# Centring the first tile ahead of its queries, and three fp32r passes for the gate layer and the first expert, in a cross-attention and mixture-of-experts kernel

## The edit

At the front, the first tile is only centred (its mean subtracted) before its transposes; the root of its variance is spread over the partitions by one product with ones, copied to `root_first`, and multiplied into both halves of the queries on VectorE, with the bias added on ScalarE. Two unit pairs now share banks side by side, units wait for the fourth product, the first scores wait per unit, the second tile is normalised behind the low parts of the units, and the high part of batch 1's context moves from VectorE to ScalarE. Later, the weights of the gate layer (`g1`) and of the first expert's first layer (`z`) are split into high and low parts during batches 11 to 15, the transposed tokens are split too, and both layers run in three fp32r passes in place of one fp32 product.

```diff
@@ -76,7 +76,7 @@
 
 
 UNITS = [(first, count, half, k, None) for first, count in ((0, 2), (2, 5)) for half in range(2) for k in range(2)]
-UNIT_BANKS = (2, 6, 4, 0, 6, 4, 2, 6)
+UNIT_BANKS = (4, 6, 4, 6, 6, 4, 2, 6)
 LATE_UNITS, LATE_FROM = 8, 7
 UNITS += [(LATE_FROM, B - LATE_FROM, half, k, v) for half in range(2) for k in range(2) for v in range(2)]
 LATE_BANKS = (4, 0, 4, 2, 4, 0, 4, 2)
...
@@ -526,6 +549,9 @@
                 if s + 2 < B:
                     context_low(s + 2)
                 context_rows_low(s)
+                if s == 14:
+                    pool.wait_ge(z_high_done, 1)
+                    pool.tensor_tensor(z_low[:, 0], z_raw[:, 0], z_high[0][:], ALU.subtract).then_inc(z_low_done, 1)
                 if s == 3:
                     pool.wait_ge(masks_set, 2)
                     pool.tensor_copy(head_rows_r[:], head_rows[:]).then_inc(rows_set, 1)
...
@@ -570,8 +596,8 @@
 
             def tokens_copy(t):
                 act.wait_ge(x_tr, TT + t + 1)
-                act.activation(xt_first[:, t], banks[:, XT_BANKS[t], 0:IT * TR].rearrange("p (k r) -> p k r", k=IT), ACT.Copy)\
-                    .then_inc(x_copied, 1)
+                act.activation(xt_parts[:, 0, t], banks[:, XT_BANKS[t], 0:IT * TR].rearrange("p (k r) -> p k r", k=IT), ACT.Copy)\
+                    .then_inc(xt_high, 1)
 
             def exp(b, half):
                 act.wait_ge(max_done, 2 * b + half + 1)
...
@@ -609,26 +635,40 @@
                 act.activation(root_rep[:], banks[:, ROOT_BANK, 0:TOK], ACT.Copy).then_inc(root_done, 1)
 
             def unit_high(u):
-                act.wait_ge(qt_mm, u + 1)
+                act.wait_ge(qt_mm, max(u + 1, 4))
+                if u in (2, 3):
+                    act.wait_ge(qt_low, u - 1)
                 act.activation(unit_place(u, 0), unit_out(u), ACT.Copy).then_inc(qt_high, 1)
 
             def queries_act(t):
                 act.wait_ge(q_mm, 2 * t + 2)
                 for m in range(2):
                     act.activation(q_pairs[:, 1, BT * t:BT * t + BT, m], queries_of(t, 1), ACT.Identity,
-                                   bias=bq_rows[:, m:m + 1], scale=pair_rows[:, m:m + 1]).then_inc(q_act, 1)
+                                   bias=bq_rows[:, 1, m:m + 1], scale=pair_rows[:, m:m + 1]).then_inc(q_act, 1)
+
+            def second_context_high():
+                act.wait_ge(*ct_arrived(1))
+                act.wait_ge(pad_set, 1)
+                act.activation(ct_of(1)[:, 0], ct_raw_of(1), ACT.Copy).then_inc(ct_second_high, 1)
 
             act.dma_start(x_sb[:, 1], x[:, 1]).then_inc(x_loaded[1], 16)
             act.dma_start(small_sb[:], small).then_inc(small_loaded, 16)
             act.wait_ge(x_tr, 1)
             act.activation(xt_first[:, 0], front_tokens(0), ACT.Copy).then_inc(xt_act, 1)
-            act.wait_ge(bq_set, 1)
-            queries_act(0)
+            act.wait_ge(root_first_mm, 1)
+            act.activation(root_first[:], banks[:, FIRST_ROOT_BANK, 0:TR], ACT.Copy).then_inc(root_first_done, 1)
+            act.wait_ge(bq_set, 2)
+            for n in range(4):
+                half, m = divmod(n, 2)
+                act.wait_ge(q_scaled, n + 1)
+                act.activation(q_pairs[:, half, 0:BT, m], q_pairs[:, half, 0:BT, m], ACT.Identity, bias=bq_rows[:, half, m:m + 1])\
+                    .then_inc(q_act, 1)
             first_context_high()
             unit_high(0)
             unit_high(1)
             unit_high(2)
             unit_high(3)
+            second_context_high()
             context_rows_high(0)
             exp(0, 0)
             unit_high(4)
...
@@ -664,6 +704,12 @@
                     act.wait_ge(wo_step, 1)
                     act.activation(wo_sb[:, :, C], wo_sum[:], ACT.Copy, scale=1.0 / C).then_inc(wo_step, 1)
                     act.activation(wo_neg[:], wo_sum[:], ACT.Copy, scale=-1.0 / C).then_inc(wo_step, 1)
+                if s in (13, 14):
+                    act.wait_ge(z_loaded, 16 * FIRST)
+                    act.activation(z_high[s - 13][:], z_raw[:, s - 13], ACT.Copy).then_inc(z_high_done, 1)
+                if s == 11:
+                    act.wait_ge(g1_loaded, 16)
+                    act.activation(g1_high[:], g1_raw[:], ACT.Copy).then_inc(g1_high_done, 1)
                 if s == 12:
                     act.wait_ge(x_aggr, TT)
                     act.activation(x_neg[:], x_mean[:, :, 0], ACT.Copy, scale=-1.0).then_inc(x_negated, 1)
...
@@ -831,27 +877,34 @@
             dve.wait_ge(x_loaded[0], 16)
             statistics(x_sb, 0)
             aggregate(mean_var, 1, tiles=(0,))
+            dve.tensor_scalar(x_cent[:, 0, :], x_sb[:, 0, :], mean_var[:, 0, 0:1], None, ALU.subtract).then_inc(norm_done, 1)
             first_guess(slice(0, 1))
             cubic(slice(0, 1))
             newton(slice(0, 1))
-            normalised(0)
+            dve.tensor_scalar(root_diag[:, 0], ident[0:TR, 0:TR], root[:, 0:1], None, ALU.mult).then_inc(diag_first, 1)
+            dve.wait_ge(small_loaded, 16)
+            dve.wait_ge(pairs_set, 1)
+            for half in range(2):
+                dve.tensor_scalar(bq_rows[:, half], pair_rows[:], bq_sb[:, half:half + 1], None, ALU.mult).then_inc(bq_set, 1)
+            dve.wait_ge(root_first_done, 1)
+            for half in range(2):
+                dve.wait_ge(q_mm, half + 1)
+                for m in range(2):
+                    dve.scalar_tensor_tensor(out=q_pairs[:, half, 0:BT, m], in0=queries_of(0, half), scalar=pair_rows[:, m:m + 1],
+                                             in1=root_first[:].rearrange("p (b t) -> p b t", t=NT), op0=ALU.mult, op1=ALU.mult)\
+                        .then_inc(q_scaled, 1)
             dve.wait_ge(x_loaded[1], 16)
             statistics(x_sb, 1)
-            dve.wait_ge(small_loaded, 16)
-            dve.wait_ge(pairs_set, 1)
-            dve.tensor_scalar(bq_rows[:], pair_rows[:], bq_sb[:, 1:2], None, ALU.mult).then_inc(bq_set, 1)
             aggregate(mean_var, 2, tiles=(1,))
             first_guess(slice(1, 2))
             cubic(slice(1, 2))
-            queries_dve(0)
-            newton(slice(1, 2))
-            normalised(1)
             dve.wait_ge(ct_loaded[0], 16)
             dve.wait_ge(pad_set, 1)
             dve.tensor_copy(ct_of(0)[:, 0, 0], ct_raw[:, 0, 0]).then_inc(ct_first_dve, 1)
             for u in range(4):
                 unit_low(u)
-            context_high(1)
+            newton(slice(1, 2))
+            normalised(1)
             dve.wait_ge(x_tr, 2)
             dve.tensor_copy(xt_first[:, 1], front_tokens(1)).then_inc(xt_dve, 1)
             row_max(0, 0)
@@ -891,6 +944,12 @@
                         statistics(x_sb, t)
                 if s == 11:
                     aggregate(x_mean, 2 * TT, x_aggr)
+                if s == 14:
+                    dve.wait_ge(g1_high_done, 1)
+                    dve.tensor_tensor(g1_low[:], g1_raw[:], g1_high[:], ALU.subtract).then_inc(g1_low_done, 1)
+                if s == 15:
+                    dve.wait_ge(z_high_done, 2)
+                    dve.tensor_tensor(z_low[:, 1], z_raw[:, 1], z_high[1][:], ALU.subtract).then_inc(z_low_done, 1)
                 if s == B:
 
                     dve.wait_ge(exp_done, 2 * B)
...
@@ -924,6 +983,10 @@
             dve.wait_ge(cent_done, TT)
             for t in range(TT):
                 statistics(x_cent, t)
+            for t in range(TT):
+                dve.wait_ge(xt_high, t + 1)
+                dve.tensor_tensor(xt_parts[:, 1, t], banks[:, XT_BANKS[t], 0:IT * TR].rearrange("p (k r) -> p k r", k=IT),
+                                  xt_parts[:, 0, t], ALU.subtract).then_inc(xt_low, 1)
             aggregate(mean_var, 3 * TT)
 
             def mean_out():
...
@@ -1136,15 +1201,13 @@
                 pe.wait_ge(ct_first_act, 1)
                 pe.wait_ge(ct_first_dve, 1)
                 for half in range(2):
-                    pe.wait_ge(qt_high, 2 * (half + 1))
-                    pass_of(0, half, 0, 0, True, False)
+                    pass_of(0, half, 0, 0, True, False, qt_high)
                 for half in range(2):
-                    pe.wait_ge(qt_low, 2 * (half + 1))
-                    pass_of(0, half, 1, 0, False, False)
-                token_transpose(1, norm_done, front_tokens)
+                    pass_of(0, half, 1, 0, False, False, qt_low)
                 pe.wait_ge(ct_low, 1)
                 for half in range(2):
                     pass_of(0, half, 0, 1, False, True).then_inc(sc_mm[half], 1)
+                token_transpose(1, norm_done, front_tokens)
 
             def scores(b, half):
                 if half == 0:
@@ -1218,6 +1281,9 @@
             pe.wait_ge(xt_act, 1)
             for half in range(2):
                 queries(0, half)
+            pe.wait_ge(ones_set, 1)
+            pe.wait_ge(diag_first, 1)
+            pe.matmul(banks[:, FIRST_ROOT_BANK, 0:TR], ones[0:TR, :], root_diag[:, 0], start=True, stop=True).then_inc(root_first_mm, 1)
```

(73 more changed lines are left out.)

## What the kernel has to compute

```python
# x (16,112,256), ctx (16,375,256); 16 heads of 16; 8 experts, hidden 1024
x = x + xattn(layernorm(x), ctx)
x = x + ffn(layernorm(x))

def xattn(q, kv):
    qp = heads(q @ w_q + b_q); kp, vp = heads(kv @ w_kv + b_kv)
    a = softmax(qp @ kp.T * SCALE)
    return merge(a @ vp) @ w_out + b_out

def ffn(t):                                   # per position, mean over the 16 batches
    h = relu(t @ gW1.T + gb1)
    g = (h @ gW2.T + gb2).mean(axis=batch)    # a weight per expert
    W1, b1, W2, b2 = (mix(g, w) for w in (eW1, eb1, eW2, eb2))
    return relu(t @ W1.T + b1) @ W2.T + b2
```

## The kernel as it stood

| | |
|---|---|
| time, median of 3 runs | 192.97 us (192.51 to 193.11) |
| profiled execution: its own time, span of the slowest core | 192.84 us, 191.0 us |
| granted TensorE clock | 0.998 to 1.0 on all cores |
| busy share PE, PEld, DVE, ACT, POOL | 97, 90, 73, 52, 62% |
| chain that ended last, by engine | PE 93%, DVE 3%, ACT 1%, issue 1% |
| L1345 (first expert), L1335 (gate layer) on that chain | 3%, 1% |
| L1029, low part of a weight chunk on DVE, 128x1024, x10 | mean 1588 ns |
| L600, high part of a weight chunk on ACT, 128x1024, x30 | mean 1058 ns |

### One profiled run, no edit

One profiled execution on the slowest core, in us unless ns is written; L12 is line 12 of the kernel. 1 busy time (PEld: TensorE's weight loads), 2 busy tenths in 40 slices (PEclk: granted clock), 3 DMA queues, 4 the chain that ended last, 5 costly groups with the idle time before them and its releaser, 6 DMA issues.

```text
span 191.0 us, 3517 instructions; the slowest of 8 cores (189.9 to 191.0 us)
## 1 busy us (share of the span) xinstructions
PE 185.0 (97%) x1334; PEld 171.9 (90%) x1334; DVE 139.5 (73%) x249; ACT 99.4 (52%) x185; POOL 118.6 (62%) x76
## 2 busy tenths in 40 slices
PE   6989999999999999999999999999999999999994
PEld 6976798889999999999768999999999999999994
DVE  3567877895998797786828499917707889596962
ACT  2066877666566757767663144744643743526200
POOL 4059287687899887856790459879296442545500
PEclk9999999999999999999999999999999999999999
DMA  7833646958569989950054300473876709784001
GB/s 122 236 129 102 222 98 156 262 179 217 159 183 293 308 232 287 291 190 2 2 206 127 102 8 3 118 217 107 291 248 163 290 9 347 204 292 142 0 3 48
DMA packets 13361, 31.50 MB, mean 165 GB/s; under 512 B 1632, under 2 KB 6688, under 8 KB 13344
## 3 DMA queue, kind: packets, MB, share of 16 engines
q1 hardware_dynamic: 13072, 31.15, 54.1%
q10 hardware_dynamic: 272, 0.13, 0.2%
HBM read 31.04 MB, written 0.23 MB: 164 GB/s over the span
## 4 chain that ended last, share of the span: by engine, by line
PE 93%; DVE 3%; issue 1%; ACT 1%; POOL 0%; POOLq 0%
PE banks L298 28%; PE banks L1130 17%; PE banks L301 14%; PE banks L313 13%; PE banks L1171 5%; PE banks L1196 4%; PE banks L1345 3%; PE banks L1225 3%; PE banks L1300 1%; PE banks L1325 1%; PE banks L1335 1%; PE banks L1214 1%; DVE recip_parts L912 1%; DVE ut L819 1%; ACT pt_parts L588 1%
## 5 line engine op out<-in xcount | busy, mean ns | idle before, releaser
L557 POOL TENSOR_TENSOR w_parts<-raw,w_parts 128x1024 fp32r<-128x1024 f32 x20 | 48.7, 2448 | 29.0 <-ACT w_parts L600 24.2
L600 ACT ACTIVATE w_parts<-raw 128x1024 fp32r<-128x1024 f32 x30 | 31.7, 1058 | 26.7 <-PE banks L301 9.9
L513 POOL TENSOR_TENSOR ct_parts<-ct_raw,ct_parts 128x752 fp32r<-128x752 f32 x15 | 27.4, 1824 | 21.9 <-DVE ct_parts L802 13.7
L298 PE MATMUL banks<-ht_parts,w_parts 128*128 128x448 f32 x112 | 34.8, 373 | 0.0
L1130 PE MATMUL banks<-ct_parts,qt_parts 128*112 128x376 f32 x180 | 34.1, 336 | 0.6 <-DVE qt_parts L824 0.6
L1130 PEld LDWEIGHTS banks<-ct_parts,qt_parts 128*112 128x112 f32 x180 | 30.2, 175 | 1.4 <-DVE qt_parts L824 0.8
L298 PE MATMUL banks<-pt_parts,cn_parts 128*128 128x448 f32 (+1 forms) x90 | 30.7, 389 | 0.5 <-DVE ut L819 0.2
L518 POOL TENSOR_TENSOR cn_parts<-cn_raw,cn_parts 128x768 fp32r<-128x768 f32 x15 | 28.0, 1867 | 2.4 <-ACT cn_parts L569 2.3
L301 PE MATMUL banks<-ht_parts,w_parts 128*128 128x224 f32 x112 | 27.6, 267 | 0.0
L581 ACT ACTIVATE probs<-banks,minus_max 112x375 f32<-112x375 f32 x32 | 18.4, 574 | 13.3 <-DVE minus_max L806 13.3
L1029 DVE TENSOR_TENSOR w_parts<-raw,w_parts 128x1024 fp32r<-128x1024 f32 x10 | 15.8, 1588 | 8.2 <-ACT w_parts L600 8.2
(11 more groups left out here) (141 smaller groups left out, 302.2 us busy)
## 6 DMA issues: line engine op xcount, KB each, us to landing
raw<-in_w SPq DMA_DIRECT2D x30, 512.0 KB, 4.7
cn_raw<-in_ctx_n SPq DMA_DIRECT2D x15, 384.0 KB, 5.5
ct_raw<-in_ctx_t SPq DMA_DIRECT2D x15, 375.0 KB, 6.1
z_raw<-in_w SPq DMA_DIRECT2D x2, 512.0 KB, 7.2
cn_last_raw<-in_ctx_n SPq DMA_DIRECT2D x1, 384.0 KB, 6.1
ct_third_raw<-in_ctx_t SPq DMA_DIRECT2D x1, 375.0 KB, 8.4
wq_raw<-in_wq SPq DMA_DIRECT2D x1, 256.0 KB, 3.0
wk_raw<-in_wkt SPq DMA_DIRECT2D x1, 256.0 KB, 5.0
```

What stands on the lines that cost most here:

```text
L298: return pe.matmul(banks[:, bank, 0:2 * width], left(0), both, start=first, stop=last)
L513: pool.tensor_tensor(ct_of(b)[:, 1], ct_raw_of(b), ct_of(b)[:, 0], ALU.subtract)\
L557: pool.tensor_tensor(w_parts[:, slot(n), 1], raw[:, slot(n)], w_parts[:, slot(n), 0], ALU.subtract)\
L600: act.activation(w_parts[:, slot(n), 0], raw[:, slot(n)], ACT.Copy).then_inc(w_high, 1)
```

## On the chip

The edit cost 2.0% of the run time.

The change made the kernel slower: 197.09 us (median of 5 runs) against 192.94 us, a ratio of 1.0201 (95% interval 1.0179 to 1.0224), or 4.15 us. The profiled execution took 196.75 us, with a span of 195.0 us.

A forecast was written before the change was run, and what follows sets the result against it. The prediction took TensorE, busy 97% of the span, to set the end. Front +1.5 us, splits before the heads +0.7 and gate −0.9 made +1.3 together: 194.3 us, range 192.8 to 195.7.

The forecast's parts named there:

- The front gains nothing ahead of the queries: Front, first tile: centred over a microsecond earlier, but thirteen warm-up products hold TensorE until its transposes at 7.36 us; nothing gained.
- The root behind the queries costs 1.0 us: Front, after the queries: a product, a copy, four VectorE multiplies and a ScalarE bias put the key products 1.0 us later.
- The front costs 1.5 us in all: Whole front: later key products, units waiting for the fourth product and low parts, second tile moved back; sum +1.5 us.
- The late splits cost 0.7 us: Before the heads: splitting weights puts 1024 elements on VectorE (1.59 us) before the low probabilities; idle hides half, +0.7 us.
- The three passes return 0.9 us: Gate and first expert: 16 expert products and the gate's four save about 0.9 us; the delayed root returns little; −0.9 us.
- The other way out: First two batches' slack takes the front's delay, splits hide under VectorE's idle time: 192.2 us; faster by over 0.3% given 0.13.

## Review

### Why the prediction was wrong

It forecast slower, for a reason that held in part, but 194.3 us with a range of 192.8 to 195.7, against 197.09. The main cause of the loss is the front: alone it cost 3.5 us, where the prediction had 1.5.

- **The front gains nothing ahead of the queries: right.** The prediction said that the warm-up products hold TensorE until about 7.3 us whatever is centred earlier. On the slowest core the centred tile was ready at 4.93 us and its transposes started at 7.03; over the cores the first query product started at 7.68 us, before at 7.69 (medians).
- **The root behind the queries costs 1.0 us: right.** From the first query product to the first key product it is 2.92 us, before 1.96.
- **The front costs 1.5 us in all: the step that failed.** With the front's part alone the kernel was 3.5 us slower, and this is the main cause of the 4.15 us. Behind the 1.0 for the root the prediction left 0.5 us for the waits of the units, the late normalising of the second tile and its later transposes, and it had no term for a lower clock of TensorE or a slower VectorE. From the first key product to the first scores 0.42 us are lost: the 32 key products take 1.69 us in place of 1.22, as their weight loads wait within for the queries that ScalarE biases (0.15 us) and for the first products of all four units (0.24). The wait between them and the scores is no longer than before (0.59, before 0.65). The stretch from the first scores to batch 2's key products takes 1.88 us more than before (12.99 against 11.11), as two durations were not the old ones. TensorE, partly idle from 10 to 14 us, was granted 0.50 of its clock from 14 to past 16 us, so that twelve score products took 4.10 us. And the second tile's normalising on VectorE took 1.98 us in place of 0.41, beside a subtraction of GpSimd.
- **These two cover each other on six of the eight cores.** With products added that held the clock at 1.00 there, the transposes still waited for the late normalising and nothing was gained; with only the normalising moved early the products were still slow and nothing was gained; with both, the stretch took 11.95 us, 1.0 us less. That did not make the kernel faster by its slowest core (ratio to the kernel before 1.0204), as the added products cost 0.3 us ahead of the scores and 0.4 us more went at the end of the batches. Of the 0.84 us of the stretch that remain, 0.42 lie between the first two score products and the last ten, which need the high parts of the last two units; the rest was not taken apart. On the other two cores the half clock came only behind the wait for the normalising, and the stretch took 14.4 us.
- **The late splits cost 0.7 us: undersized.** The prediction counted one split of 1024 elements on VectorE, 1.59 us, of which 0.8 were to hide (by these numbers 0.8 stay and not 0.7). There is another on VectorE a batch earlier (1.94 us), and one on GpSimd (3.36 us) ahead of the last rows' low part, which TensorE waited for another 0.58 us. From transposing batch 14 to weighing batch 15 it took 6.42 us in place of 5.07: 1.35 us. With the three low parts in other places this was 5.07 us again, and that kernel, with the front as before, was 0.8 us faster than the kernel before (ratio 0.9958).
- **The three passes return 0.9 us: right.** From weighing batch 15 to expert 1 the full change takes 18.12 us, before 19.03, the later root included. The rates used, 0.20 us a record of the two-record product and 0.12 a record of the passes, give 0.8 for the 20 products.
- **The other way out, slack that takes up the delays, did not come.** The loop between gave back 0.14 us, and the splits did not hide.

The sum of the terms as measured: 3.5 for the front alone, 1.35 for the splits, less 0.91, is 3.9 of the 4.15 us. The largest part is the front, and 1.0 us of it is the coupled loss at the first scores. These are medians, and the time is that of the slowest core: two cores lost 1.4 to 1.5 us more at the first scores, and two others, the slowest among them, 0.6 to 0.7 us more at the end of the batches. The splits and passes with the front as before measured +1.0 us, 0.6 more than these terms, and the cause of that is open.

The Trainium skill's "TensorE: Matmul & The Clock Gate", Part 1, says that the throttled state is the default and that activity releases it, and gives this gate two states, 1.2 and 2.4 GHz. The rows of the front agree: 0.50 or 1.00, with values between only in the microseconds in which it changes. The Trainium skill's "GPSIMD Engine Reference", 1. Specifications, has GpSimd share its SBUF interfaces with VectorE, in contention with instructions in a two-port mode or with two SBUF inputs. The rows agree that the two contend: the normalising took 0.41 us with GpSimd idle and 1.98 beside its subtraction, ending 0.15 us after it. Which of the two kinds of instruction the normalising is, no row shows.

### What to carry to other kernels

When a change opens gaps on TensorE, look at the granted clock of the stretch behind them as well as at the gaps: there a product may last twice as long as the row it was priced from. Price an operation that moves by the engines that will run beside it at its new place, since the same normalising took 0.41 us with GpSimd idle and 1.98 us beside a subtraction of GpSimd. And where two late things end at the same moment, undoing one shows nothing; undo both before either is called harmless.

### What the runs showed that I had not expected

- TensorE had products in every microsecond ahead of the half clock: 0.33, 0.86, 0.54 and 0.74 us busy in those from 10 to 14. In the kernel before, 0.56 us busy between 11 and 12, followed by 0.79, left the clock at 1.00.
- GpSimd's split of 128x1024 took 3.36 us beside one of VectorE's and 2.41 us with the low parts moved; VectorE's took 1.57 and 1.21. Which engine loses when they meet is not always the same: in the kernel before, VectorE's cast of 128x752 took its usual 0.54 us beside a subtraction of GpSimd that took 2.25 us, 1.87 on average; with both edits to the front the same cast took 1.50 us beside another.
- A gain of 0.8 us lay in the change: the three passes alone, once their low parts stand where the engines wait anyway.
